# A pre-norm retention and expert layer on eight cores: the load queue without its wait for the second sequence

## The chip, the cores and the metric

The kernel runs on the 8 cores of one Trainium2 chip. The metric is device time in microseconds of the slowest core. Every core runs the same program on its own two sequences, with its own copy of the weights in its inputs, and the cores exchange nothing.

## The reference

What is computed, for x of 16 sequences, 512 tokens and 128 channels:

```
x = x + retention(layernorm(x))      # 16 heads of 8 channels
x = x + experts(layernorm(x))        # 8 experts, the best 2 of each token, and a shared one

retention: q, k, v = x @ wq.T, x @ wk.T, x @ wv.T
           scores  = (q . k) * gamma[head] ** (i - j)   for j <= i, else 0
           y       = scores @ v
           y       = (y - mean) * rsqrt(var + eps)      # over all tokens and the head's channels
           out     = (y * gn_w + gn_b) @ wo.T
experts:   probs   = softmax(x @ router_w); the two largest weigh silu(x @ w1[e]) @ w2[e]
           shared  = sigmoid(x @ gate_w) * ((silu(x @ g) * (x @ u)) @ down)
```

All values are float32.

## The kernel before

**Tiling.** A core has two sequences (s = 0, 1) of 512 tokens, in four tiles of 128 tokens or two halves of 256. Each engine has a list of steps written out by hand, at the end of its block, and runs them strictly in this order; semaphores order the engines against each other. The steps of the two sequences are interleaved in these lists: the retention of sequence 0 starts first, that of sequence 1 follows while it runs, and the experts come behind.

**Start.** TensorE runs 15 matrix products on zeros (`keep_warm`, line 1350) and then the transposes of the normalised tokens. VectorE makes the statistics of the first norm (`stats1`, line 770) as the halves of sequence 0 land (`x_loaded[0]`, `x_loaded[1]`); sequence 1 lands as a whole (`x_loaded[2]`), and `stats1(1, 0)` waits for it. That step stands in VectorE's list between `x_low(0, 0)` and `q_decay(0, 0)`. The three projection weights are one array `wqkv` of 128 x 384. ScalarE waits for it (`wqkv_high`, line 541) and copies it to a rounded high part; VectorE makes the low part (`wqkv_low`, line 758), and only then TensorE can project (`project_qk_high`, line 1163). ScalarE's list behind `wqkv_high` begins with `x_high(0, 0)`.

**Loads.** All loads but the identity matrix (ScalarE's queue, line 550) are issued by SP, in the order of its block (lines 421 to 430): sequence 0 in two halves of 128 KB, wqkv (192 KB), mats (decay factors, the causal mask and head marks, 200 KB), sequence 1 (256 KB), the decay table of the states (224 KB); then w1 (640 KB), and the arrays of the later stages under one semaphore `ffn_loaded`: the averaging matrix (64 KB), the group norm's parameters (1 KB), wo (64 KB), the router (4.5 KB) and w2 (576 KB). `load` is at line 410 (its DMA is line 411 in the profile). w1 is loaded into the memory that later holds the hidden values of sequence 1 (`hh`, lines 203 and 204), so the profile calls its load hh<-in_w; the tile names of w2, rw and the like are cut to w.

**Who waits for these arrays.** ScalarE copies w1 to its high part (`w1_high`, line 536) in its list behind `keep_v(1, 0)`; GpSimd then makes the low part (`w1_low`, line 455), for TensorE's `up_high(0)` (line 1312). For `ffn_loaded` TensorE waits in `head_means(0)` (line 1283), ScalarE in `gn_negative` (line 557). mats is waited for by VectorE's `q_decay(0, 0)` (line 795) and others, the decay table by `states(0, 0)` (line 830). VectorE's `mask_q(0, 1, 0)` (line 809) and GpSimd's `weigh_scores` (line 461) are two further steps that the prediction names. After its loads SP has only the stores of finished outputs (lines 431 to 435).

Of the kernel before, what the change touches and what calls it, by code (L numbers as in the profile page):

```python
# [103 lines left out]
def preln_layer_kernel(nc, x_d, wqkv_d, wo_d, w1_d, w2_d, rw_d, gn_d, decay_d, ident_d, mats_d, sel_d, out_d):  # L104
# [10 lines left out]
    with ctx:  # L115
# [3 lines left out]
        def sem(name):  # L119
            return ctx.enter_context(nc.semaphore(name))  # L120
# [140 lines left out]
        x_loaded = [sem(f"x_loaded{n}") for n in range(SEQ + 1)]  # L261
# [109 lines left out]
        def tile_summed(s, t):  # L371

            return (dve_out, 1) if (s, t) == LAST else (pool_out, s * NT + t + 1)
# [34 lines left out]
        @block.sync  # L408
        def _(sp):
            def load(dst, src, loaded):  # L410
                sp.dma_start(dst, src).then_inc(loaded, 16)

            def store(s, h):
                sp.wait_ge(*tile_summed(s, 2 * h + 1))
                sp.dma_start(out_v[s][:, h], res[:, s, 2 * h:2 * h + 2]).then_inc(out_stored, 16)

            def store_tile(s, t):
                sp.wait_ge(*tile_summed(s, t))
                sp.dma_start(out_v[s][:, t // 2, t % 2], res[:, s, t]).then_inc(out_stored, 16)

            load(xin[:, 0, 0:2], x_v[0][:, 0], x_loaded[0])
            load(xin[:, 0, 2:4], x_v[0][:, 1], x_loaded[1])
            load(wqkv[:], wqkv_d, wqkv_loaded)
            load(mats[:], mats_d, mats_loaded)
            load(xin[:, 1].rearrange("p (h n) c -> p h n c", n=2), x_v[1], x_loaded[2])
            load(state_decay[:], decay_d.rearrange("p (n c) -> p n c", c=CHUNK), tables_loaded)
            sp.wait_ge(x_loaded[2], 16)
            load(w1, w1_d, w1_loaded)
            for dst, src in ((avg8, sel_d), (gnp, gn_d), (wo, wo_d), (rw, rw_d), (w2, w2_d)):
                load(dst[:], src, ffn_loaded)  # L430
            store(0, 0)
            store(0, 1)
            store(1, 0)
            store_tile(1, 3)
            sp.wait_ge(out_stored, 16 * 5)
# [1078 lines left out]
```

## Time and profile before

| what | value |
|---|---|
| median of 3 runs | 75.76 us (75.5, 75.76, 76.48) |
| the profiled execution's own time | 75.57 us |
| its span on the slowest core, core 2 | 73.7 us |
| spans of the eight cores | 73.3, 72.6, 73.7, 72.8, 73.6, 72.8, 72.6, 73.0 us |
| TensorE busy on core 2 | 66.3 us, 90% |
| VectorE busy on core 2 | 55.5 us, 75% |
| ScalarE busy on core 2 | 40.6 us, 55% |
| GpSimd busy on core 2 | 34.6 us, 47% |
| moved by DMA on one core | 3.26 MB, mean 44 GB/s |

A span runs from a core's first to its last instruction; the execution's own time has 1.9 us more around the longest span. The busy shares are means over stages that have different limits, so they don't say what sets the end. The chain of waits does: it is followed back from the last instruction, at each step to what released it. SPq and ACTq in the rows are the queues from which SP and ScalarE issue DMAs; POOL is GpSimd, DVE is VectorE, ACT is ScalarE, PE is TensorE. All rows below are of the same execution, of core 2 where no other core is named.

### The profile page before, as it was taken

The numbers are of one execution on the slowest core, as the hardware profiler recorded it, in microseconds if no ns is written. First come the engines' busy times: TensorE is split into PE (matmuls) and PEld (weight loads), VectorE is DVE, ScalarE is ACT, GpSimd is POOL, SyncE is SP. The second block draws the span as 40 slices with busy tenths as digits, with TensorE's granted clock in tenths as the row PEclk, the third lists the DMA queues.
The fourth block names the chain that finished last, engine by engine and source line by source line (L and its number), as shares of the span: only waits on it lengthen the run. The fifth ranks groups of instructions, "written<-read, shape, count | busy, mean of one in ns | idle before, by whom it ended". The sixth has DMA issues, their size and how long they took to land.

```text
span 73.6 us, 2221 instructions; the slowest of 8 cores (72.6 to 73.7 us)
## 1 busy us (share of the span) xinstructions
PE 65.4 (89%) x827; PEld 53.6 (73%) x827; DVE 55.4 (75%) x237; ACT 40.7 (55%) x111; POOL 34.6 (47%) x50
## 2 busy tenths in 40 slices
PE   3995799989999769999799999999999999999900
PEld 2433696776778556887488898999988989999800
DVE  1281999998969969799868379894999961884960
ACT  6203269919684299420737999255748389365400
POOL 6433055794997088625003003300386008889950
PEclk9999999999999999999999999999999999999998
DMA  0979179740000000000000000000000200020022
GB/s 3 192 130 276 61 198 269 124 169 0 13 0 0 9 0 0 4 9 0 0 9 0 0 0 0 0 0 4 9 0 0 71 0 0 0 71 0 0 71 76
DMA packets 2730, 3.26 MB, mean 44 GB/s; under 512 B 544, under 2 KB 2464, under 8 KB 2720
## 3 DMA queue, kind: packets, MB, share of 16 engines
q1 hardware_dynamic: 2432, 3.00, 16.0%
q10 hardware_dynamic: 288, 0.13, 0.6%
q8 instruction: 6, 0.10, 0.6%
q14 instruction: 4, 0.03, 0.2%
HBM read 2.60 MB, written 0.52 MB: 42 GB/s over the span
## 4 chain that ended last, share of the span: by engine, by line
PE 72%; DVE 12%; DMA 7%; issue 2%; ACT 2%; SPq 1%
PE bank L1342 22%; DMA wqkv<-in_wqkv 7%; PE bank L1150 7%; PE bank L1151 6%; PE bank L1152 6%; PE bank L1251 5%; PE bank L1278 5%; PE bank L1294 3%; PE bank L1208 3%; PE bank L1224 3%; PE bank L1308 2%; PE bank L1180 2%; PE bank L1319 2%; PE bank L1171 2%; DVE kt L821 1%
## 5 line engine op out<-in xcount | busy, mean ns | idle before, releaser
L1342 PEld LDWEIGHTS bank<-w,hh 128*128 128x128 f32 x144 | 17.4, 192 | 0.6
L1342 PE MATMUL bank<-w,hh 128*128 128x128 f32 x144 | 17.8, 275 | 0.0
L645 ACT ACTIVATE hh<-bank 128x512 f32<-128x512 f32 x16 | 9.2, 602 | 3.8 <-PE bank L1152 3.6
L992 DVE SCALAR_TENSOR_TENSOR res<-bank,cw,res 128x128 f32<-128x128 f32 x24 | 8.2, 341 | 3.6 <-PE bank L1342 3.6
L483 POOL TENSOR_TENSOR accs<-accs 128x256 f32<-128x256 f32 x7 | 5.1, 731 | 10.8 <-DVE accs L992 6.2
L466 POOL TENSOR_TENSOR sm<-sm,mats 128x512 f32<-128x512 f32 x7 | 8.9, 1282 | 1.5 <-ACT sm L534 1.5
L654 ACT ACTIVATE accs<-bank,cw 128x128 f32<-128x128 f32 x21 | 6.2, 369 | 2.3 <-PE bank L1342 2.2
L575 ACT ACTIVATE qbd<-qt,mats 128x256 f32<-128x256 f32 x13 | 6.0, 507 | 1.9 <-DVE qt L799 1.8
L1150 PE MATMUL bank<-x2T_hi,w_hi 128*128 128x512 f32 x16 | 6.9, 433 | 0.0
L1151 PE MATMUL bank<-x2T_lo,w_hi 128*128 128x512 f32 x16 | 6.3, 395 | 0.0
L1152 PE MATMUL bank<-x2T_hi,w_lo 128*128 128x512 f32 x16 | 6.3, 393 | 0.0
L1350 PE MATMUL bank<-idle_in 128*128 128x384 bf16 x19 | 5.1, 440 | 1.1 <-DVE idle_in L999 1.1
L476 POOL TENSOR_TENSOR rs<-ve,mhalf 128x2 f32<-128x2 f32 x4 | 2.8, 700 | 7.1 <-DVE ve L914 7.1
L827 DVE TENSOR_TENSOR sm<-bank,mats 128x512 f32<-128x512 f32 x9 | 6.0, 683 | 0.0
L992 DVE SCALAR_TENSOR_TENSOR accs<-bank,cw,accs 128x128 f32<-128x128 f32 x17 | 5.8, 342 | 0.0
L1224 PE MATMUL bank<-vbd,kt 128*64 128x64 f32 (+1 forms) x64 | 3.9, 238 | 1.0 <-DVE kt L821 1.0
L1224 PEld LDWEIGHTS bank<-vbd,kt 128*64 128x64 f32 (+1 forms) x64 | 2.8, 134 | 2.6 <-ACT vbd L534 1.1
L1350 PEld LDWEIGHTS bank<-idle_in 128*128 128x128 bf16 x19 | 2.3, 128 | 3.2 <-issue 1.9
L1278 PE MATMUL bank<-sm,vbd 64*32 64x128 f32 x256 | 4.6, 273 | 0.1
L471 POOL TENSOR_TENSOR grs<-gve,mhalf 128x1 f32<-128x1 f32 x2 | 1.1, 568 | 7.4 <-DVE gve L890 7.4
L1208 PE MATMUL bank<-qbd,kT 32*64 32x256 f32 x128 | 4.5, 387 | 0.0
L1278 PEld LDWEIGHTS bank<-sm,vbd 64*32 64x32 f32 x256 | 3.6, 105 | 0.7 <-issue 0.5
(119 smaller groups left out, 147.5 us busy)
## 6 DMA issues: line engine op xcount, KB each, us to landing
hh<-in_w SPq DMA_DIRECT2D x1, 640.0 KB, 4.7
w<-in_w SPq DMA_DIRECT2D x1, 576.0 KB, 6.2
out<-res SPq DMA_DIRECT2D x3, 128.0 KB, 1.7
xin<-in_x SPq DMA_DIRECT2D x2, 128.0 KB, 2.7
xin<-in_x SPq DMA_DIRECT2D x1, 256.0 KB, 5.7
state_decay<-in_decay SPq DMA_DIRECT2D x1, 224.0 KB, 5.9
mats<-in_mats SPq DMA_DIRECT2D x1, 200.0 KB, 5.5
wqkv<-in_wqkv SPq DMA_DIRECT2D x1, 192.0 KB, 5.0
```

What stands on the lines that cost most here:

```text
L466: nc.gpsimd.tensor_tensor(weighed(s, p, g), weighed(s, p, g), rep(causal, 2 * HQ), ALU.mult).then_inc(pool_s, 1)
L645: nc.scalar.activation(out, bank("up", s, n)[:, :], ACT.Silu).then_inc(act_silu, 1)
L654: nc.scalar.activation(accs[:, t % 2, n, :], tile(bank("down", s, t, g), n), ACT.Copy, scale=cw[:, s, t, e:e + 1]).then_inc(act_moe, 1)
L992: nc.vector.scalar_tensor_tensor(acc, y, w, acc, ALU.mult, ALU.add).then_inc(dve_moe, 1)
L1150: nc.tensor.matmul(out, w_hi, x_hi, start=True, stop=False)
L1151: nc.tensor.matmul(out, w_hi, x_lo, start=False, stop=False)
L1152: return nc.tensor.matmul(out, w_lo, x_hi, start=False, stop=True)
L1208: last = nc.tensor.matmul(by_head(out), kT[rows, s, own], qbd[rows, s, :, own], start=True, stop=True)
L1224: ins = nc.tensor.matmul(out.rearrange("p (q j d) -> p q j d", q=2, j=PAIRS), kt[keys, s, n, rows], diag_of(s, n, r, half), start=start, s ...
L1278: last = nc.tensor.matmul(by_head(bank("y", s, p, c)[rows, (t % 2) * PAIRED:(t % 2) * PAIRED + PAIRED]), vbd[keys, s, t, j, rows], weighed ...
L1342: mm = nc.tensor.matmul(tile(bank("down", s, t, g), n), tile(hh[:, s, e, :], t), tile(w2, e), start=True, stop=True)
L1350: nc.tensor.matmul(banks[WARM_BANK][:, 0:3 * P], idle_in[:, 0:P], idle_in[:], start=True, stop=True)
```

## The change

One line of SP's list goes: the wait for the landing of sequence 1 that stands between the load of the decay table and the load of w1. SP then issues w1 and the five arrays behind it straight after the six loads before. Nothing else differs.

```diff
             load(mats[:], mats_d, mats_loaded)
             load(xin[:, 1].rearrange("p (h n) c -> p h n c", n=2), x_v[1], x_loaded[2])
             load(state_decay[:], decay_d.rearrange("p (n c) -> p n c", c=CHUNK), tables_loaded)
-            sp.wait_ge(x_loaded[2], 16)
             load(w1, w1_d, w1_loaded)
             for dst, src in ((avg8, sel_d), (gnp, gn_d), (wo, wo_d), (rw, rw_d), (w2, w2_d)):
                 load(dst[:], src, ffn_loaded)
```

## Rows read from the trace of the kernel before

**Rows 1.** The view of the cores: span, mean granted clock.

```profile
core 2: 73.7 us, clock 1.000
...
core 6: 72.6 us, clock 0.992
core 7: 73.0 us, clock 1.000
```

**Rows 2.** The chain of waits in order of time: start us, us, what.

```profile
1.64 5.46 DMA wqkv<-in_wqkv
```

**Rows 3.** The same piece of the chain on core 6, then on core 7.

```profile
1.63 4.68 DMA wqkv<-in_wqkv
...
1.63 4.49 DMA wqkv<-in_wqkv
```

**Rows 4.** The waits of SP's queue: us in total, times, longest.

```profile
SPq L411 <- DMA xin<-in_x: 5.1, 1, 5.1
```

**Rows 5.** The timeline of SP: start us, us, issue (decay table, w1, w2).

```profile
3.05 0.47 SPq L411 DMA_DIRECT2D state_decay<-in_decay  x1
8.67 0.33 SPq L411 DMA_DIRECT2D hh<-in_w  x1
...
10.94 0.43 SPq L411 DMA_DIRECT2D w<-in_w  x1
```

**Rows 6.** The DMA issues: KB, us from issue to landing.

```profile
hh<-in_w SPq DMA_DIRECT2D x1, 640.0 KB, 5.0
w<-in_w SPq DMA_DIRECT2D x1, 576.0 KB, 6.1
...
xin<-in_x SPq DMA_DIRECT2D x1, 256.0 KB, 6.1
state_decay<-in_decay SPq DMA_DIRECT2D x1, 224.0 KB, 6.2
```

**Rows 7.** Stretches: us from:to and length, engines' busy us, clock, DMA share, GB/s.

```profile
3.50:5.00 1.50, 1.50 (x7) 0.68 (x5) 1.29 (x11) 0.00 (x0) 0.70 (x1) 1.00 0.77 53
5.00:7.00 2.00, 2.00 (x9) 1.15 (x8) 0.67 (x3) 0.00 (x0) 0.70 (x1) 1.00 0.90 236
7.00:8.00 1.00, 0.41 (x3) 0.02 (x1) 0.33 (x1) 0.81 (x2) 0.00 (x0) 1.00 0.72 231
8.00:8.67 0.67, 0.39 (x3) 0.39 (x4) 0.67 (x4) 0.00 (x0) 0.00 (x0) 1.00 0.36 137
...
10.50:13.70 3.20, 3.20 (x60) 2.44 (x59) 3.04 (x16) 3.13 (x11) 1.73 (x2) 1.00 1.00 263
```

**Rows 8.** The timeline of the arrays' readers: start us, us, instruction.

```profile
8.99 0.48 DVE L770 BATCH_NORM_STATS2 st<-xin 128x6 f32<-128x128 f32 x2
...
17.36 1.27 ACT L534 ACTIVATE w_hi<-hh 128x1280 fp32r<-128x1280 f32 x1
...
25.48 0.28 PE L1288 MATMUL bank<-gmv,avg 128*128 128x2 f32 x2
...
27.82 0.19 ACT L559 ACTIVATE gn_neg<-gnp 128x1 f32<-128x1 f32 x1
```

**Rows 9.** The timeline of core 7, VectorE; in brackets idle us before.

```profile
8.45 0.49 DVE L770 BATCH_NORM_STATS2 st<-xin 128x6 f32<-128x128 f32 x2 [0.35 <-DMA xin<-in_x]
```

**Rows 10.** GpSimd's line 466: duration ns min/median/max, then its first three in the timeline.

```profile
L466 POOL TENSOR_TENSOR sm<-sm,mats x7: 1267/1275/1324, 13.8 to 30.1; 128x512 f32<-128x512 f32 x7
...
13.84 3.81 POOL L466 TENSOR_TENSOR sm<-sm,mats 128x512 f32<-128x512 f32 x3 [1.00 <-ACT sm L534]
```

**Rows 11.** Core 1: a stretch as in rows 7, and SP's issue in it.

```profile
10.00:10.50 0.50, 0.50 (x7) 0.50 (x5) 0.47 (x6) 0.50 (x3) 0.15 (x1) 1.00 1.09 451
...
10.20 0.43 SPq L411 DMA_DIRECT2D w<-in_w  x1
```

**Rows 12.** VectorE's line 812 on core 2, then on core 6: duration ns.

```profile
L812 DVE TENSOR_SCALAR qbd<-qt,mats x1: 1360/1360/1360, 13.9 to 13.9; 128x256 f32<-128x256 f32 x1
...
L812 DVE TENSOR_SCALAR qbd<-qt,mats x1: 345/345/345, 13.1 to 13.1; 128x256 f32<-128x256 f32 x1
```

## The prediction

> **What bounds the kernel now.** I read the view of the cores first, then the chain of waits, then the load queue. The cores' spans lie between 72.6 and 73.7 us, all at a granted clock near 1.0, and the slowest is core 2 [rows 1]. The chain of core 2 is, from 1.64 us on, one transfer of 5.46 us: the projection weights wqkv, landed at 7.10 us [rows 2]. Everything after it is compute, 73.7 - 7.10 = 66.6 us. On core 6 wqkv lands at 6.31 us, on core 7 at 6.12 us [rows 3]; what follows takes 66.3 and 66.9 us. So a core ends about 66.6 us (within 0.3) after its wqkv has landed, and the kernel is as long as the slowest core's landing makes it. A change to the loads can act in three places: on that landing, on the landing of a later array that somebody waits for, or on the compute that loads run beside.
>
> **The change, part by part.** *What is removed.* SP waits once, 5.1 us, for the second sequence's input [rows 4]. Its sixth load (the decay table) is issued at 3.05 us and takes 0.47, so SP is free at 3.52; w1 goes out at 8.67 and w2, the last, at 10.94, ending at 11.37 [rows 5]. The six issues thus take 11.37 - 8.67 = 2.70 us of SP. After the change they run from 3.5 to about 6.2 us. Behind them on SP stand only the stores, whose first is far later, so SP's own time costs nothing either way. No engine other than SP issues or waits for anything more, and no instruction is added.
>
> *When the arrays land.* Before: w1 at 8.67 + 5.0 = 13.67 us, w2 at 10.94 + 6.1 = 17.04, the decay table at 3.05 + 6.2 = 9.25, and the second sequence at 8.67, since its landing lets w1 go [rows 5, 6]. The traffic of core 2 is 53 GB/s from 3.5 to 5.0 us, 236 to 7.0, 231 to 8.0 and 137 to 8.67; from 10.5 to 13.7, with w1 in flight, it is 263 [rows 7]. The fall after 8.0 reads as a queue that runs dry: some of the 16 engines have finished what they were given and others have not. With w1 waiting behind, those engines would start on it. The room is (263 - 231) x 1.0 + (263 - 137) x 0.67 = 32 + 84 = 116 KB before 8.67. The remaining 524 KB take 524 / 263 = 2.0 us, so I estimate w1 landed at 10.7 instead of 13.7 us, and w2, with the same 3.4 us behind it as before (13.67 to 17.04), at 14.1 instead of 17.0.
>
> *Who wants them.* ScalarE reads w1 first, at 17.36 us; the first user of the later arrays is TensorE's head mean at 25.48 us, and ScalarE reads gnp at 27.82 [rows 8]. w1 had 17.36 - 13.67 = 3.7 us in hand, the others 25.48 - 17.04 = 8.4. Those instructions don't come earlier, because their engines run in order and are held by the work before them: earlier landing is worth 0. It can't be worth less, since they land earlier, unless w1 were to land 3.7 us later than now, which nothing suggests.
>
> *What the earlier traffic may cost.* The wqkv landing: w1 is issued at 3.5 us, while wqkv is in flight until 7.1. If rows are taken in the order of issue, w1's rows stand behind wqkv and the three loads after it (mats, which is 400 columns of 4 bytes on 128 partitions, so 200 KB, then 256 and 224 KB), and the cost is 0. The rival below prices the other case. The landing of the second sequence: VectorE reads it at 8.99 us on core 2, 0.32 us after it landed [rows 8]. On core 7 there is no such room: there VectorE stood 0.35 us for this very transfer [rows 9]. If the 116 KB of w1 came wholly at its expense, it would land 116 / 231 = 0.50 us later: 0.18 us past the room on core 2 (73.9 us), and 0.50 on core 7 (73.5, still below core 2). So this term is 0 to 0.2 us. I take 0.1, between the ends, since the dry engines take up w1 with capacity that is otherwise unused, but they share the way to memory with those that are late.
>
> The Trainium skill (DMA: Bandwidth & Descriptors, section "Two DMAs through the same engine are not ordered") says that within one queue of one engine the descriptors start in order, and that nothing orders transfers across the 16 engines. By the first half the wqkv term is 0; by the second w1 does start on some engines ahead of the last rows of the second sequence, which is the 0.1. The trace agrees in that the rate fades out rather than stops.
>
> *What the moved traffic may give back.* Loads now run beside compute from 10.6 to 17.0 us; after, from 7 to 14. Do loads slow the engines? GpSimd's seven score products take 1267 to 1324 ns, and three of them, from 13.84 us on, ran beside w2's load [rows 10]: at most 0.06 us each on these three, 0.2 us if all of it stood on the chain. The lower bound is -0.2, and since the median is 1275 and most ran with no load beside, I take 0.
>
> The sum: 0 (landings) + 0 (wqkv) + 0.1 (second sequence) + 0 (engines) = +0.1 us on the profiled execution's own 75.57 us (span 73.7 and 1.9 around it) gives 75.7. That execution lies 0.19 below the median of 75.76, so against the runs the forecast is **75.9 us**, no change that can be measured (a measurement of this kernel can tell about 2% from no change, 1.5 us).
>
> **The rivals.** *A, slower: w1 shares the engines from its issue on.* Place: the landing of wqkv on the slowest core. Core 2 moves 80 + 472 + 231 + 92 = 875 KB from 3.5 to 8.67 us (rates times durations of [rows 7]). With another 640 KB side by side, the 3.6 us from 3.5 to wqkv's landing stretch by 640/875, or 2.6 us: 75.8 + 2.6 = 78.4 us. It decides by 2% once some 240 KB of w1 move ahead of wqkv's last row (575 KB moved in these 3.6 us, 160 KB per us, times 1.5). For it: the last row of wqkv is late, 5.46 us after the issue. Against it: the landings keep the order of issue, wqkv 7.10, second sequence 8.67, decay table 9.25, though the table is smaller than the second sequence (224 and 256 KB [rows 6]). 5%.
>
> *B, slower: issuing itself holds the rate down.* The 53 GB/s from 3.5 to 5.0 come right behind SP's issues. If descriptors being written hold up rows in flight, the 2.7 us of issues moved there add up to 2.7 us: 78.5 us. Against it: core 1 moved 451 GB/s between 10.0 and 10.5 us, with SP issuing w2 at 10.20 [rows 11]. 3%.
>
> *C, faster, and too small to see.* On core 2 VectorE's mask (line 812) takes 1.36 us, on core 6 only 0.345 [rows 12]; core 6 is also the one whose rest is 0.3 us shorter. If the moved loads tip this on every core, the time is 75.8 - 0.3 = 75.5; with the 0.2 above, 75.3. 6%. For 2% faster, wqkv would have to land 1.5 us earlier than 7.10, below every landing seen, and the change does nothing before 3.5 us. I leave 3% for what I don't see.
>
> *D: the change doesn't do what it says.* SP may be held in its issue because the queue takes no more rows; then w1 goes out late again, with no wait in the program: 75.8 us. 8%.
>
> **How the numbers follow.** Forecast 75%, A 5%, B 3%, C 6%, D 8%, and 3% for a faster case with no name; these make it 100. C, D and the forecast lie within 2%: 0.89. A and B are slower: 0.08. Faster: 0.03. The predicted time is the forecast's, 75.9. The range: the runs shown lie 0.3 below and 0.7 above their median. Its low end is C with its 0.2, 75.3, less 0.1 of scatter: 75.2. Its high end is the forecast with 0.1 more from the second sequence and the 0.7 of scatter, and 0.2 for a part of A or B (30 KB of w1 ahead of wqkv): 76.9. That leaves out A, B and the unnamed faster case, 11%, and as much again at the edges of the scatter.
>
> **What would show it.** In the profile of the changed kernel: SP's wait of 5.1 us is gone and w1 is issued at 3.5 us, w2 at about 5.8; wqkv still lands between 6.0 and 7.1 us on all cores, and core spans less that landing are still near 66.6; the traffic goes on at over 200 GB/s for most of the time until about 14 us, with no gap between two batches. The 0.1 is right if VectorE's wait for the second sequence is at most 0.5 us on any core. The forecast is wrong if wqkv lands beyond 7.5 us on several cores (A, or B if the slow stretch after 3.5 us is longer), or if the second sequence lands more than 1 us late, and D holds if w1's issue stays past 5 us.

## The result: 0.4 us slower, below what was called measurable

The changed kernel takes 76.05 us (median of 22 runs) against 75.73 us of the kernel before (22 runs). The ratio is 1.0053, 95% interval 1.0036 to 1.0069: 0.4 us slower (0.27 to 0.52), inside the forecast range and clear of zero. The two medians, 0.32 us apart, are of all runs; each chip runs all kernels in a slower state at times, and the ratios here and below are of undisturbed runs alone (xin_behind_w1 has one such run, before_stats_later none).

The view of the cores of the changed kernel (span, granted clock):

```profile
core 0: 73.0 us, clock 1.000
core 1: 74.3 us, clock 1.000
core 2: 73.5 us, clock 1.000
core 3: 74.1 us, clock 1.000
```

The slowest core is now core 1. Core 2, slowest before at 73.7 us [rows 1], is even a little shorter, so the loss is not one that every core bears. The chain of waits of core 1 (start us, us, what):

```profile
2.56 7.34 DMA xin<-in_x
9.91 0.02 issue
9.93 0.04 DVE st L769
...
10.42 0.32 DVE qt L798
10.74 0.34 DVE xT_lo L751
```

and that of core 2:

```profile
1.64 5.31 DMA wqkv<-in_wqkv
6.95 0.02 issue
6.97 0.53 ACT wqkv_hi L533
```

(Line numbers are one lower than before.) Core 2 still hangs on wqkv, landed at 6.95 us, as in [rows 2]. Core 1 hangs on the second sequence, landed at 9.90 us; its wqkv landed at 6.87. VectorE on cores 1 and 3, as [rows 9] showed it on core 7 before (core 1 first):

```profile
9.93 0.49 DVE L769 BATCH_NORM_STATS2 st<-xin 128x6 f32<-128x128 f32 x2 [1.07 <-DMA xin<-in_x]
10.34 0.41 DVE L798 TENSOR_TENSOR qt<-bank,mats 128x256 f32<-128x256 f32 x1
```

```profile
9.81 0.49 DVE L769 BATCH_NORM_STATS2 st<-xin 128x6 f32<-128x128 f32 x2 [1.20 <-DMA xin<-in_x]
```

VectorE stands 1.07 and 1.20 us at the statistics of the second sequence, with `q_decay(0, 0)` (qt) and the low part of the second half behind it. TensorE then stands too, before its projection of the second half (core 1, then core 3):

```profile
11.22 0.36 PE L1149 MATMUL bank<-wqkv_hi,xT_hi 128*128 128x256 f32 x1 [0.63 <-DVE xT_lo L751]
```

```profile
11.10 0.36 PE L1149 MATMUL bank<-wqkv_hi,xT_hi 128*128 128x256 f32 x1 [0.75 <-DVE xT_lo L751]
```

The two cores end 67.4 and 67.5 us after wqkv's landing instead of 66.6. Taking all eight cores of both kernels, a core ends at the later of wqkv's landing + 66.6 and the second sequence's landing + 64.4 us, within 0.4.

What moved instead, in stretches of core 1 (columns as in [rows 7], the last is GB/s):

```profile
7.00:8.00 1.00, 0.00 (x0) 0.00 (x0) 0.55 (x2) 0.71 (x2) 0.00 (x0) 1.00 1.14 282
8.00:8.67 0.67, 0.61 (x5) 0.61 (x6) 0.67 (x4) 0.00 (x0) 0.00 (x0) 1.00 0.86 283
8.67:9.86 1.19, 1.19 (x12) 1.07 (x11) 0.19 (x1) 0.40 (x1) 0.00 (x0) 1.00 1.00 255
```

and of the same core in the kernel before:

```profile
7.00:8.00 1.00, 1.00 (x9) 0.76 (x7) 1.00 (x5) 0.00 (x0) 0.00 (x0) 1.00 0.37 137
8.00:8.67 0.67, 0.67 (x7) 0.59 (x6) 0.44 (x3) 0.40 (x1) 0.00 (x0) 1.00 0.03 11
```

Before, the old loads needed 137 + 7 = 144 KB after 7.0 us to be done. Now 282 + 190 + 303 = 775 KB move between 7.0 and 9.86 us, and only then has the second sequence landed. The packets of this stretch on core 1:

```profile
DMA packets 489, 0.78 MB, mean 271 GB/s; under 512 B 100, under 2 KB 409, under 8 KB 489
```

A row of w1 is 640 KB / 128 = 5120 bytes and a row of every older load is under 2 KB, so 489 - 409 = 80 packets are rows of w1 (at most the last few are of w2): some 400 KB, a good half. They start while rows of the older loads are still to come. The rest, some 330 KB without the small arrays, is the older loads'. So core 1 was also further behind at 7.0 us than in the profile before. Core 2 of the kernel before is the nearer comparison: it had 231 + 92 = 323 KB to move after 7.0 us [rows 7], and its second sequence landed at 8.67 us, 1.2 us earlier than here. The engines that are still behind are slowed too, by an estimate from these rows: a busy engine moved 137 / (0.37 x 16) = 23 GB/s on core 1 before and 231 / (0.72 x 16) = 20 on core 2, and 282 / (1.14 x 16) = 15 GB/s now. The Trainium skill says why a landing waits for the last of them (DMA: Bandwidth & Descriptors, section "Why a DMA increments its semaphore by 16 and not by 1"): the up to 16 engines of a transfer finish independently and the semaphore counts them. By that rule the landing is that of the slowest engine, and these stretches agree with it.

SP's issues on core 1 (start us, us), to set beside [rows 5]:

```profile
3.55 0.43 SPq L411 DMA_DIRECT2D hh<-in_w  x1
4.02 1.16 SPq L411 DMA_DIRECT2D avg<-in_sel  x1
5.23 1.05 SPq L411 DMA_DIRECT2D gnp<-in_gn  x1
6.32 0.94 SPq L411 DMA_DIRECT2D wo<-in_wo  x1
7.30 0.47 SPq L411 DMA_DIRECT2D rw<-in_rw  x1
7.82 0.76 SPq L411 DMA_DIRECT2D w<-in_w  x1
```

The wait is gone and w1 goes out at 3.55 us, but three of the issues behind it take 0.94 to 1.16 us. In the kernel before each of them took 0.43.

### The profile page after: what moved, and what is told of

The parts are those of the page before. It is cut to its first block, busy times and chain, and to the rows that moved or that the text cites. A ratio compares the mean times of both kernels' runs of the same rounds, so it can differ in the third digit from the quotient of the medians.

```text
span 74.3 us, 2221 instructions; the slowest of 8 cores (72.8 to 74.3 us)
## 1 busy us (share of the span) xinstructions
PE 65.4 (88%) x827; PEld 53.6 (72%) x827; DVE 55.4 (75%) x237; ACT 40.7 (55%) x111; POOL 34.6 (47%) x50
## 4 chain that ended last, share of the span: by engine, by line
PE 68%; DVE 13%; DMA 10%; issue 3%; SPq 2%; ACT 1%
PE bank L1341 22%; DMA xin<-in_x 10%; PE bank L1149 7%; PE bank L1150 6%; PE bank L1151 6%; PE bank L1250 5%; PE bank L1277 4%; PE bank L1293 3%; PE bank L1207 3%; PE bank L1223 3%; SPq L411 2%; PE bank L1307 2%; PE bank L1318 2%; DVE kt L820 1%; PE bank L1325 1%
## 5 line engine op out<-in xcount | busy, mean ns | idle before, releaser
L465 POOL TENSOR_TENSOR sm<-sm,mats 128x512 f32<-128x512 f32 x7 | 8.9, 1283 | 1.5 <-ACT sm L533 1.5
L769 DVE BATCH_NORM_STATS2 st<-xin 128x6 f32<-128x128 f32 x8 | 1.9, 283 | 3.3 <-DMA xin<-in_x 3.3
```

What stands on the lines that cost most here:

```text
L465: nc.gpsimd.tensor_tensor(weighed(s, p, g), weighed(s, p, g), rep(causal, 2 * HQ), ALU.mult).then_inc(pool_s, 1)
```

## The experiments

Three theories. **T1**: rows of w1 overtake rows of the second sequence on other engines; VectorE waits for it. **T2**: the early issues as such hold up everything, wqkv too. **T3**: scatter.

From every profile I took, for the eight cores, the time from wqkv's landing to the second sequence's (the mean), the latest landing of the second sequence, and the cores on which VectorE waited over 0.15 us for it at `stats1(1, 0)`. The spans of all eight cores are on record for the runs of each experiment; their mean scatters less than the slowest core does, and the last column gives by how much it lies above that of the kernel before on the same chip (with two standard errors):

| kernel | ratio to before (95%) | gap of landings, us | latest | cores that wait | mean span, us |
|---|---|---|---|---|---|
| before | 1 | 1.9 | 8.7 | 2 (to 0.46 us) | 0 |
| changed | 1.0053 (1.0036, 1.0069) | 2.3 | 9.9 | 5 (to 1.20) | not on record |
| after_again | 1.0034 (1.0005, 1.0063) | 2.6 | 9.9 | 7 (to 1.19) | +0.31 (0.08) |
| wait_behind_w1 | 1.0063 (1.0030, 1.0096) | 2.2 | 9.6 | 5 (to 0.94) | +0.31 (0.10) |
| wait_wqkv | 1.0027 (0.9982, 1.0072) | 2.2 | 9.1 | 4 (to 1.07) | +0.13 (0.10) |
| small_early | 0.9991 (0.9960, 1.0022) | 1.9 | 8.9 | 1 (0.77) | +0.08 (0.09) |
| xin_halves (below) | 1.0022 (0.9996, 1.0048) | 1.4 (first half) | 8.8 (first half) | 0 | +0.08 (0.08) |

**after_again**, the changed kernel unedited.

> The changed kernel once more, beside the others on the same chip. Theory T1: rows of w1 start on DMA engines that are through with the older loads while other engines still have rows of the second sequence; this lands later, and a core ends at the later of wqkv's landing + 66.6 us and the second sequence's landing + 64.4 us. T2: it is the issuing of six more loads, ahead of wqkv's landing, that holds everything up, wqkv too. T3: there is no effect, only scatter. T1 and T2: 0.3 to 0.5 us above the kernel before. T3: within 0.1. T1 for the profile: wqkv lands as before (6.0 to 7.1 us), the second sequence up to 1.8 us later on single cores. T2: wqkv later by 0.3 us or more on most cores.

Measured 76.05 us, ratio 1.0034, +0.26 us: a little under the 0.3 to 0.5 us expected and clear of zero. With the result above, whose interval begins at 0.27 us, this goes against T3. wqkv landed between 5.8 and 7.2 us with a mean of 6.6 us (6.4 before).

**wait_behind_w1**

```diff
             load(w1, w1_d, w1_loaded)
+            sp.wait_ge(x_loaded[2], 16)
             for dst, src in ((avg8, sel_d), ...
```

> Only w1 is issued early; the wait stands behind it, ahead of the five arrays of the later stages. T1: as the changed kernel, +0.3 to +0.5 us against the kernel before, since w1 alone has more rows (640 KB) than the engines can move before the second sequence has landed. T2: one of six issues is early, so at most +0.1 us.

Ratio 1.0063, +0.48 us: w1 alone brings the whole loss, as T1 has it. The chain of its slowest core, 5:

```profile
2.57 7.01 DMA xin<-in_x
```

**small_early**

```diff
+            for dst, src in ((avg8, sel_d), (gnp, gn_d), (wo, wo_d), (rw, rw_d)):
+                load(dst[:], src, ffn_loaded)
             sp.wait_ge(x_loaded[2], 16)
             load(w1, w1_d, w1_loaded)
+            load(w2[:], w2_d, ffn_loaded)
```

> The four small arrays (averaging matrix, group norm's parameters, wo, router: 133 KB, 512 rows in all) are issued with no wait; the wait for the second sequence stands behind them, ahead of w1 and w2. T1: about a fifth of w1's bytes are there to go ahead of the second sequence's last rows, so +0.1 us at most. T2: four of six issues are early, so +0.2 to +0.3 us.

Ratio 0.9991: four of six issues early cost nothing (the interval ends at +0.17 us), which goes against T2. SP's issues there, on core 1:

```profile
3.55 0.43 SPq L411 DMA_DIRECT2D avg<-in_sel  x1
4.02 0.43 SPq L411 DMA_DIRECT2D gnp<-in_gn  x1
4.49 0.43 SPq L411 DMA_DIRECT2D wo<-in_wo  x1
4.97 0.43 SPq L411 DMA_DIRECT2D rw<-in_rw  x1
```

On this core they take 0.43 us each, between 3.5 and 5.4 us; on three others one of the four took 0.51 to 1.23. In the changed kernel every core has two or more issues over 0.5 us. So w1 in front of them makes long issues common, but it is neither the only cause nor enough: in wait_wqkv, where w1 goes out at 6.1 us or later, all issues behind it take 0.43 to 0.44 us.

**wait_wqkv**

```diff
-            sp.wait_ge(x_loaded[2], 16)
+            sp.wait_ge(wqkv_loaded, 16)
```

> The wait stands where it stood but asks for wqkv's landing instead of the second sequence's, so w1 is issued at 6.0 to 7.1 us instead of 3.5. T1: the first row of w1 then moves 1 to 2 us after its issue, at 7.5 to 8.5 us, when nearly all rows of the second sequence are through: 0 to +0.1 us against the kernel before, second sequence landed by 8.8 us. T2: nothing is issued ahead of wqkv's landing, so 0; but if issuing alone delays rows in flight, the second sequence lands later here too, and it is +0.2 or more.

Ratio 1.0027, interval -0.18% to +0.72%: undecided as a time. The profile says more: the second sequence landed at up to 9.1 us, not by 8.8, and VectorE waited up to 1.07 us on four cores. T1's number for the landing missed: w1 issued at 6.1 to 7.4 us still gets in front. The mean span, +0.13 us, says that less of the loss is left than in the changed kernel.

**xin_behind_w1**: the load of the second sequence moved behind `load(w1, ...)`, no wait.

> The changed kernel (no wait) with the second sequence issued behind w1. It lands about where w1 landed in the changed kernel, at 11.0 to 13.0 us, 2.5 to 3 us later than now. T1 (a core ends 64.4 us after the second sequence has landed, where this is later than wqkv's landing + 66.6): spans of 75.4 to 77.4 us and a time of 78.5 to 79.5 us; more, if TensorE's idle time ahead of it lowers its granted clock on some cores. T2 (the loss is that of early issues as such): as the changed kernel, 76.05.

It took 79.35 us, inside T1's range, but this is a single value. The cores:

```profile
core 0: 76.1 us, clock 1.000
core 1: 77.6 us, clock 0.978
core 2: 76.3 us, clock 1.000
```

On core 0 the chain begins with

```profile
3.53 8.01 DMA xin<-in_x
```

that is a landing at 11.54 us, and the core ends 64.5 us later; core 2, at full clock too, 64.4 us after its own. So the second sequence's landing passes one to one into the end. Core 1 lost more, in stretches (PE busy, ..., clock, DMA share, GB/s):

```profile
11.00:13.00 2.00, 0.00 (x0) 0.00 (x0) 0.79 (x4) 0.00 (x0) 0.00 (x0) 1.00 0.63 237
13.00:15.00 2.00, 1.50 (x8) 1.53 (x8) 1.54 (x11) 1.63 (x5) 1.27 (x2) 0.68 0.02 9
15.00:17.00 2.00, 2.00 (x34) 0.94 (x33) 1.61 (x6) 1.35 (x4) 0.69 (x1) 0.50 0.00 0
17.00:19.00 2.00, 2.00 (x38) 1.35 (x30) 1.21 (x5) 1.60 (x5) 0.86 (x1) 0.96 0.04 8
```

TensorE did nothing for 2 us, and its granted clock then stood at 0.50 (the 1.2 GHz level) from 15 to 17 us. Core 2 did nothing from 11 to 13 us either and kept clock 1.00; it had been busy for 1.67 of the 2 us before, core 1 for 0.99.

**xin_halves**, on the changed kernel:

```diff
-            load(xin[:, 1].rearrange("p (h n) c -> p h n c", n=2), x_v[1], x_loaded[2])
+            load(xin[:, 1, 0:2], x_v[1][:, 0], x_loaded[2])
+            load(xin[:, 1, 2:4], x_v[1][:, 1], x_loaded[3])
...
-                dve.wait_ge(x_loaded[h if s == 0 else s + 1], 16)
+                dve.wait_ge(x_loaded[2 * s + h], 16)
```

> The changed kernel (no wait) with the second sequence loaded in two halves of 128 KB, each with a semaphore of its own: VectorE's stats1(1, 0) asks for the first half only, stats1(1, 1), which it reaches 1.4 us later, for the second. No step of any engine is moved; SP issues one DMA more. T1 (the loss comes in as VectorE's wait at stats1(1, 0)): the first half lands some 0.5 us or more ahead of the second and the second has 1.4 us more in hand, so VectorE waits at most 0.3 us on a core and the time is 0 to +0.15 us against the kernel before (the changed kernel: +0.3 to +0.4). If the loss also comes in through a later wqkv, +0.2 us or more stay though VectorE no longer waits.

Ratio 1.0022 (0.9996 to 1.0048), +0.17 us. In its profile VectorE waits for the second sequence on no core, and all eight end 66.6 to 66.7 us after wqkv's landing. Core 2, slowest:

```profile
8.84 0.49 DVE L770 BATCH_NORM_STATS2 st<-xin 128x6 f32<-128x128 f32 x2
9.49 0.42 DVE L799 TENSOR_TENSOR qt<-bank,mats 128x256 f32<-128x256 f32 x1 [0.17 <-PE bank L1180]
```

The wait is gone; whether the rest of 0.17 us is real, the interval doesn't say, and by its ratio alone this kernel can't be told from the changed one. The mean span can: +0.08 us against +0.31 in after_again. So most of the loss goes with VectorE's wait, though w1 is still issued early (at 4.0 us).

**xin_early**: on the changed kernel, the load of the second sequence ahead of that of mats.

> The changed kernel (no wait) with the second sequence issued ahead of mats, straight behind wqkv. T1: the second sequence now has mats and the decay table between itself and w1 and lands by 8.5 us on every core; mats takes its place, landing up to 9.8 us on single cores, but is wanted only 2.65 us after wqkv's landing instead of 1.9. So two thirds or more of the loss goes: 0 to +0.15 us against the kernel before. T2 (issues, wqkv): still +0.4 us.

Ratio 1.0035 (1.0008 to 1.0062), +0.26 us: T1's number missed. VectorE waits for the second sequence nowhere (landed by 8.7 us), but mats lands at up to 9.9 us, and on core 0 VectorE stands for it:

```profile
9.53 0.42 DVE L798 TENSOR_TENSOR qt<-bank,mats 128x256 f32<-128x256 f32 x1 [0.28 <-DMA mats<-in_mats]
```

Its slowest core, 4, hung on wqkv, landed at 7.7 us. The mean span is 0.36 us (0.09) above the kernel before, as much as for the changed kernel, and the profile's waits explain little of it: the cores end 66.7 us after wqkv's landing on average. Where this loss comes from stays open; a later wqkv (mean 6.8 us here) is one candidate, and one profile can't say whether that is scatter.

**after_stats_later** and **before_stats_later**: with and without SP's wait removed, `stats1(1, 0)` moved in VectorE's list behind `x_low(0, 1)`.

> The changed kernel with one step of VectorE moved: the first statistics of the second sequence, stats1(1, 0), stand behind x_low(0, 1) instead of ahead of q_decay(0, 0). T1 (the loss comes in through VectorE, which stands at this step while the second sequence is late, with q_decay behind it): the step now asks for the sequence some 1.4 us later, so a late landing no longer shows, but VectorE loses the 0.3 to 0.5 us of work that it used to do while TensorE was projecting. So the time is that of the next kernel, which has the same move and the wait kept, within 0.1 us: about 76.0 to 76.1 for both. If the loss comes in elsewhere (T2), this one stays 0.4 us above the next, at 76.4 to 76.5.

> The kernel before (wait kept) with the same move of stats1(1, 0). T1 and T2 both: +0.3 to +0.5 us against the kernel before, the price of the move itself. It is the base for the run ahead of it.

78.9 and 79.67 us, ratios 1.0456 (1.0390 to 1.0522) and 1.0554 (1.0484 to 1.0623). The second has no run that could be set beside the first, so the two times are not compared. The price of the move was put at 0.3 to 0.5 us and is over 3, so both numbers missed. The profiles allow one comparison: the cores at a clock of 0.99 or more end 68.0 to 68.1 us after wqkv's landing in both kernels, six of them without the wait and three with it. That is in line with T1, by which a late second sequence no longer shows once the step stands later. It also puts the price of the move at 1.4 us at full clock. Most of it shows in VectorE and GpSimd of core 1 with the move and without the wait:

```profile
12.81 2.09 DVE L790 TENSOR_SCALAR xn<-xin,mv,rs 128x128 f32<-128x128 f32 x4 [0.16 <-POOL rs L452]
14.82 1.38 DVE L811 TENSOR_SCALAR qbd<-qt,mats 128x256 f32<-128x256 f32 x1
```

```profile
13.55 3.78 POOL L465 TENSOR_TENSOR sm<-sm,mats 128x512 f32<-128x512 f32 x3 [0.78 <-ACT sm L533]
```

and in those of core 2 of the changed kernel, which did not wait for the second sequence:

```profile
12.74 1.12 DVE L790 TENSOR_SCALAR xn<-xin,mv,rs 128x128 f32<-128x128 f32 x4
13.77 1.36 DVE L811 TENSOR_SCALAR qbd<-qt,mats 128x256 f32<-128x256 f32 x1
```

```profile
13.70 3.82 POOL L465 TENSOR_TENSOR sm<-sm,mats 128x512 f32<-128x512 f32 x3 [1.00 <-ACT sm L533]
```

With the move the four normalisations begin 6.2 us after wqkv's landing instead of 5.8, run into GpSimd's score product and take 2.09 instead of 1.12 us. On some cores the clock fell as well (0.969 and 0.974 with the wait removed), and these end 69.3 and 69.7 us after wqkv's landing; they are the slowest and make the rest of the price.

**wqkv_second**: on the kernel before, wqkv issued between the halves of the first sequence.

> The kernel before (wait kept) with wqkv issued between the two halves of the first sequence, 0.45 us earlier. If the end is wqkv's landing + 66.6 us, the landing and the end come up to 0.45 us earlier: -0.2 to -0.45 us; but the second half of the first sequence lands later, by up to 192 KB at 250 GB/s = 0.8 us, which its 2 to 3 us in hand ahead of wqkv's landing cover. If the landing is set by a stretch of low rate from 3.5 to 5 us that hits every row then in flight, the place in the queue is worth less: 0 to -0.1 us.

Ratio 1.0202 (1.0143 to 1.0262), +1.5 us where up to 0.45 us of gain was expected. wqkv landed at 3.9 to 5.0 us, 2 us earlier on average, and the end did not follow; on core 1 the chain now begins with the first sequence's second half:

```profile
1.63 3.86 DMA xin<-in_x
```

**wqkv_on_act** and **wqkv_on_act_nowait**: wqkv issued by ScalarE ahead of the identity, with SP's wait and without.

> The kernel before (wait kept) with wqkv issued by ScalarE, as its first DMA, at 0.86 us instead of SP's third at 1.64; every later issue of SP is then 0.47 us earlier. If wqkv's landing is what the end hangs on, and an array is spared when it is issued before the stretch of low rate from 3 to 5 us (as it was when wqkv was SP's second, landed at 4.1 us), then wqkv lands at 4 to 5 us, both halves of the first sequence by 4.5, and the next bound is the second sequence's landing (8.0 to 8.4) + 64.4: 72.4 to 72.8 us of span and 74.6 to 75.0 us. Rival: the second half of the first sequence falls into the slow stretch instead, as in the run with wqkv as SP's second, and the time is 75.6 to 77.

> The same without SP's wait. T1: with wqkv out of the way the end hangs on the second sequence's landing on every core, so the rows of w1 that go ahead of it cost more than in the changed kernel: +0.5 to +1.0 us against the run with the wait. T2: +0.4 at most, as there. If the rival of that run holds, the difference is 0 to 0.4.

Ratios 1.0003 (0.9964 to 1.0041) and 1.0017 (0.9992 to 1.0043). wqkv landed at 3.6 to 4.6 us, yet the gain of 0.6 us or more that was expected is not measured. The rival named there fits: on core 1, with the wait, the chain begins with the first sequence's second half, landed at 5.3 us, and its norm. Without the wait VectorE waited up to 0.62 us for the second sequence on three cores, with it on none; T1's cost of +0.5 to +1.0 us did not come, and the intervals of the two overlap. No version run here beats the kernel before.

## Why the prediction was right in its direction and short in one term

- **SP.** The wait goes and w1 is issued at 3.55 us, as forecast; w2 was to go at about 5.8 us and goes at 6.5 to 7.8, since the issues behind w1 are held. Nothing hangs on it. Rival D was right by this much and no more.
- **Landings of w1 and w2.** Core 2: 11.7 and 13.7 us, against 10.7 and 14.1. Nobody waits for either, and this is worth 0.
- **wqkv: 0.** It landed at 6.2 to 6.9 us on the eight cores (6.0 to 7.1 before). Rivals A and B, which moved it by over 2 us, are out. The mean over the cores moved from 6.4 to 6.6 us, but it is 6.4 to 6.7 in the four profiles in which w1 is issued only once wqkv has landed (before, before_stats_later, small_early, wait_wqkv) and 6.3 to 6.8 in the six in which it is issued before that (changed, after_again, wait_behind_w1, xin_halves, xin_early, after_stats_later). So a shift of 0.1 or 0.2 us is within the scatter of the profiles and stays open; xin_early leaves room for one.
- **Second sequence: 0 to 0.2 us, taken as 0.1.** This is the term that was mis-sized. The whole is +0.4 us, and the profile puts the loss of the slowest cores here: VectorE's wait was to be at most 0.5 us on any core and was 1.07 and 1.20; the second sequence landed 2.0 and 1.8 us later than before on cores 1 and 3, 1.2 and 1.4 us of it beyond the shift of wqkv's landing there, and for more than 1 us the prediction itself had said that it would be wrong. The mechanism was named, but its bound of 0.5 us did not hold. It filled the room up to 8.67 us of core 2 with 116 KB of w1, as if the older load then were through. But w1's rows put that end off, and so make more room for themselves, until 775 KB had moved on core 1, some 400 KB of them w1's. It also set the bound on core 2, the slowest, and held that the cores with no room would stay below it. It named core 7 alone; core 5 had stood 0.46 us for the second sequence before. The loss made another core the slowest.
- **The number.** 75.9 us lies near the measured 76.05, but the change was put at +0.1 us and was +0.4. What held the result inside the range was the room left for scatter, not this term; that part is luck. The prediction also took anything under 2% for unmeasurable, and 22 runs of each kernel told 0.5% from zero.
- **Engines beside loads: 0.** GpSimd's seven score products have a mean of 1283 ns on core 1; before, on core 2, it was 1283 as well. Rival C was not needed.

Shown: w1 alone is enough (wait_behind_w1), small arrays cost 0.17 us at most (small_early), the landing passes one to one into the end (xin_behind_w1), without VectorE's wait the cores are back at 66.6 us and most of the loss is gone (xin_halves), and rows of w1 move before the second sequence has landed (the packets of core 1). Argued from rates, not shown row by row: that engines with rows of w1 slow those that are behind. Which engine carried which row, the profile doesn't tell.

## What to carry to other kernels

Order of issue is no order of landing: a large transfer queued behind a small urgent one delays it, since each landing waits for its slowest engine while the others are at work on what is behind (here 640 KB put a landing off by about 1.2 us, and the kernel's end by 0.4). Before taking away a wait on a load queue, look for the array with the least time in hand on every core, not only on the slowest, and don't bound its delay by the time at which it lands now. And a step of VectorE that seems free to move may be what keeps the next ones out of GpSimd's way.

## What was not expected of the hardware

Three of SP's issues on core 1 took 0.94 to 1.16 us each with w1 queued ahead of them at 3.55 us, and 0.43 us with w1 queued ahead at 6.1 us or later; what holds an issue is not shown. An array's place in the queue mattered more here than its size: wqkv (192 KB) took 4.4 to 5.5 us on the eight cores as SP's third load and 2.7 to 3.8 us as its second, while the half of the first sequence (128 KB) that was then third took 3.9 to 5.0 us, against 2.2 to 3.5 as the second.

And on VectorE the mask at line 812 takes 1.36 us or 0.345 us [rows 12], and four normalisations 1.12 or 2.09 us. All of the long ones met a product of GpSimd. The short mask of core 6 met one too, and there it was the product that took longer, 1.52 instead of 1.27 us:

```profile
L466 POOL TENSOR_TENSOR sm<-sm,mats x7: 1264/1274/1519, 13.1 to 28.8; 128x512 f32<-128x512 f32 x7
```

The Trainium skill (SBUF — State Buffer, section "Who interferes with whom") has GpSimd share VectorE's second pair of ports; where an instruction of VectorE uses both pairs, whichever engine issues first holds the shared one for its whole instruction and the other is blocked. The trace agrees: the extra 1.0 us of VectorE is near the 1.27 us of one product [rows 10], and the product's extra 0.25 us on core 6 is near the 0.345 us of the mask.
